# Idle matmuls ahead of the feed-forward tiles, and one matmul in place of a transpose and a spread

### Which function is being tuned?

```python
x = x + attention(mix(x, cond_weights[tok]))
y = mix(x, cond2_weights[tok])                         # 1024 x 512
in_scale  = max(max(abs(y)), 1e-12) / 448              # one number for the whole tensor
a   = fp8_e4m3(clip(y / in_scale)) * in_scale
f   = a @ (fp8_e4m3(qweight) * weight_scale).T + bias
out_scale = max(max(abs(f)), 1e-12) / 448              # again one number
x = x + clip(f / out_scale) * out_scale
```

### What does the change do?

Three things are edited, all on PE and DVE in the tail, with a smaller constant table at the start.

- **Spreading the largest value.** The weights of one float32 matmul are the column `col` repeated 128 times, its moving operand is the identity. Every partition of the result then holds all 128 values, and DVE reduces each of them to the same largest value, which it writes back to `col`. The transpose, the reduction of one row, the second matmul, the tile `row` and the ones in `cst` go away.
- **Idle matmuls around the first spread.** `hold_clock` issues matmuls of 128x512 whose results nobody reads: 3 before `spread_max(0)` and 15 behind it, into bank 2.
- **Idle matmuls ahead of the tiles.** For each of tiles 1 to 7, 3 more stand before the bias matmul, into the tile's own bank, 21 in all.

```diff
-C_COS, ..., C_IDENT, C_TRI, C_ONE = 0, 32, 64, 68, 100, 104, 232, 264
-C_WIDTH = C_ONE + P
+C_COS, ..., C_IDENT, C_TRI = 0, 32, 64, 68, 100, 104, 232
+C_WIDTH = C_TRI + T
...
-                pe.transpose(ps[0:1, 0:P], col[:, 4 * n:4 * n + 1], ident).then_inc(tail_mm, 1)
-                pe.wait_ge(tail_vec, 5 * n + 2)
-                pe.matmul(ps[:, P:P + 1], cst[0:1, C_ONE:C_ONE + P], row[0:1, n:n + 1],
+                pe.matmul(ps[:, 0:P], col[:, 4 * n:4 * n + 1].broadcast_to([P, P]), ident,
                           start=True, stop=True).then_inc(tail_mm, 1)
+            def hold_clock(dst, count):
+                for _ in range(count):
+                    pe.matmul(dst, w8[:, 0, 0:P], w8[:, 0, :], start=True, stop=True)
+            hold_clock(bank[2][:], 3)
             spread_max(0)
+            hold_clock(bank[2][:], 15)
...
                 else:
+                    hold_clock(bank[t][:], 3)
                     pe.matmul(bank[t][:], ones_r[:], bias_parts, start=True, stop=False)
...
-                dve.wait_ge(tail_mm, 2 * n + 1)
-                dve.tensor_reduce(row[0:1, n:n + 1], ps[0:1, 0:P], AX_X, ALU.max).then_inc(tail_vec, 1)
-                dve.wait_ge(tail_mm, 2 * n + 2)
-                return ps[:, P:P + 1]
+                dve.wait_ge(tail_mm, n + 1)
+                dve.tensor_reduce(col[:, 4 * n:4 * n + 1], ps[:, 0:P], AX_X, ALU.max).then_inc(tail_vec, 1)
+                dve.wait_ge(tail_vec, 5 * n + 2)
+                return col[:, 4 * n:4 * n + 1]
```

More of the change, by code:

```diff
@@ L35 @@
 LEAST = 1.5 * 2.0 ** 14
-C_COS, C_SIN, C_SVAL, C_CSEL, C_BLOCK, C_IDENT, C_TRI, C_ONE = 0, 32, 64, 68, 100, 104, 232, 264
-C_WIDTH = C_ONE + P
+C_COS, C_SIN, C_SVAL, C_CSEL, C_BLOCK, C_IDENT, C_TRI = 0, 32, 64, 68, 100, 104, 232
+C_WIDTH = C_TRI + T
 V_LATE = 4
@@ L70, in constant_table @@
     table[:, C_TRI:C_TRI + T] = np.where(np.arange(T)[None, :] > part[:, None] % T, MASKED, 0.0)
-    table[0, C_ONE:C_ONE + P] = 1.0
     return table
@@ L123, in build @@
         col = sb("col", [P, 12])
-        row = sb("row", [1, 4])
         ones_r = sb("ones_r", [BIAS_ROWS, P], F32R)
```

### Where does the old version spend its time?

One profiled execution on the slowest core, in us unless ns is written; L12 is line 12 of the kernel. 1 busy time (PEld: TensorE's weight loads), 2 busy tenths in 40 slices (PEclk: granted clock), 3 DMA queues, 4 the chain that ended last, 5 costly groups with the idle time before them and its releaser, 6 DMA issues.

```text
span 548.4 us, 8842 instructions
## 1 busy us (share of the span) xinstructions
PE 519.4 (95%) x3244; PEld 414.9 (76%) x3244; DVE 353.9 (65%) x536; ACT 212.3 (39%) x372; POOL 232.1 (42%) x184
## 2 busy tenths in 40 slices
PE   4999999999999999999999999999999999999680
PEld 2987888888888888888888888888888888887420
DVE  5538255666676667666766676667566756675697
ACT  2514214342534263416341634253516251612524
POOL 4426422642664266426632673267326732610002
PEclk9899999999999999999999999999999999999875
DMA  7540500020012011201020202020202000000004
GB/s 250 178 154 0 173 2 1 1 97 1 16 64 96 0 32 44 96 0 52 24 96 0 73 3 96 0 76 2 93 0 76 5 1 0 2 1 0 2 0 153
DMA packets 18046, 26.88 MB, mean 49 GB/s; under 512 B 1995, under 2 KB 6219, under 8 KB 18028
## 3 DMA queue, kind: packets, MB, share of 16 engines
q1 hardware_dynamic: 18028, 26.63, 14.4%
HBM read 24.53 MB, written 2.10 MB: 49 GB/s over the span
## 4 chain that ended last, share of the span: by engine, by line
PE 90%; DVE 7%; issue 1%; DMA 1%; SPq 0%; ACT 0%; DVEq 0%
PE bank L526 27%; PE bank L527 26%; PE bank L528 26%; PE bank L590 3%; PE bank L577 3%; PE bank L518 1%; PE bank L645 1%; DVE f_max L911 1%; PE bank L506 1%; DVE xacc L964 1%; DVE v_all L959 1%; DMA wsc<-in_L_ffn_weight_scale 1%; DVE w L759 1%; DVE q_cos L212 1%; DVE v_all L906 0%
## 5 line engine op out<-in xcount | busy, mean ns | idle before, releaser
L780 DVE TENSOR_TENSOR q_cos<-bank,cst 128x512 f32<-128x512 f32 x80 | 55.3, 691 | 105.1 <-ACT q_swap L396 105.1
L295 POOL TENSOR_TENSOR q_rot<-q_cos,q_swap 128x512 f32<-128x512 f32 x64 | 82.6, 1291 | 89.1 <-DVE q_swap L782 89.1
L526 PE MATMUL bank<-wo_hi,o_hi 128*128 128x512 f32 x256 | 101.6, 397 | 1.2 <-issue 1.2
L526 PE MATMUL bank<-hT_hi,wq_hi 128*128 128x512 f32 x256 | 101.3, 396 | 0.0
L527 PE MATMUL bank<-wo_lo,o_hi 128*128 128x512 f32 x256 | 99.8, 390 | 0.0
L527 PE MATMUL bank<-hT_lo,wq_hi 128*128 128x512 f32 x256 | 99.8, 390 | 0.0
L528 PE MATMUL bank<-wo_hi,o_lo 128*128 128x512 f32 x256 | 99.6, 389 | 0.0
L528 PE MATMUL bank<-hT_hi,wq_lo 128*128 128x512 f32 x256 | 99.6, 389 | 0.0
L395 ACT ACTIVATE q_swap<-bank 64x512 f32<-64x512 f32 x80 | 47.7, 596 | 132.1 <-PE bank L528 132.1
L825 DVE TENSOR_TENSOR xacc<-xacc,bank 128x512 f32<-128x512 f32 x64 | 43.4, 677 | 42.7 <-PE bank L528 42.5
L274 POOL TENSOR_TENSOR wo_lo<-raw_o,wo_hi 128x512 fp32r<-128x512 f32 x32 | 43.7, 1387 | 58.7 <-ACT wo_hi L385 58.7
(11 more groups left out here) (137 smaller groups left out, 721.5 us busy)
## 6 DMA issues: line engine op xcount, KB each, us to landing
raw_q<-in_L_attn_wq SPq DMA_DIRECT2D x8, 1024.0 KB, 5.6
raw_o<-in_L_attn_wo SPq DMA_DIRECT2D x8, 1024.0 KB, 5.2
xacc<-in_x SPq DMA_DIRECT2D x4, 512.0 KB, 8.0
raw_k<-in_L_attn_wk SPq DMA_DIRECT2D x8, 256.0 KB, 2.7
out<-xacc SPq DMA_DIRECT2D x8, 256.0 KB, 2.0
raw_o<-in_L_attn_wv SPq DMA_DIRECT2D x1, 1024.0 KB, 6.8
raw_q<-in_L_attn_wv SPq DMA_DIRECT2D x1, 1024.0 KB, 6.8
q_rot<-in_L_ffn_qweight SPq DMA_DIRECT2D x1, 1024.0 KB
```

The source lines that it names most:

```text
L295: pool.tensor_tensor(dst, q_cos[b][:], q_swap[b][:], ALU.add).then_inc(rope_done, 1)
L526: pe.matmul(dst, l_hi, r_hi, start=(i == 0), stop=False)
L780: dve.tensor_tensor(by_t(q_cos[b][:]), by_t(q_ps[ITEM_BANK[k]][:]), cos_b, ALU.mult).then_inc(rope_cos, 1)
```

### How long did it take before?

| | |
|---|---|
| runs | 549.91, 550.52, 550.93 us |
| profiled execution | 550.2 us |
| its span, first to last instruction | 548.4 us |
| time around the span | 1.8 us |
| mean granted TensorE clock | 0.974 |
| busy share of the span: PE, DVE, POOL, ACT | 95%, 65%, 42%, 39% |

### What was predicted before the run?

DVE was taken to bound the feed-forward tiles, with half-clock PE in its shadow. Spreads -0.62 and lag +0.22 gave -0.40 us: 549.8 from the profiled 550.2, 550.1 from the median, taken as 550.0 us; range 549.0 to 551.4.

### What happened to the run time?

Change in run time: -0.17%.

| | before | after |
|---|---|---|
| median of 20 runs each | 550.75 us | 549.55 us |
| range | 549.87 to 551.32 | 549.02 to 550.67 |
| ratio | | 0.9983, 95% interval 0.9976 to 0.9990 |
| profiled execution, its span | 550.2, 548.4 | 550.04, 548.2 |

By the ratio the changed kernel is faster by 0.9 us (0.55 to 1.3 by the interval); the medians differ by 1.2. That is clear of noise, within 0.2% and inside the forecast range, but more than the 0.4 us of the sum. The two profiled executions differ by only 0.2 us. Both facts have to be explained.

What follows compares the result with a forecast made beforehand.

Steps and rivals of the forecast that it cites:

- the sum: Whole kernel: -0.62 us for both spreads plus 0.22 for the lag, -0.40 us on the profiled 550.2.
- DVE is the chain of the tiles: Feed-forward tiles: DVE paces them with a 2.14 us period, and PE at half clock runs in its shadow.
- rival A: Tiles: half clock was on the path; strong form near 545.2 us; chance 0.12, nearly all for the weak form.
- The spread: Both spreads in the tail: each takes 0.81 instead of 1.12 us, saving 0.31 each, 0.62 for both.
- The lag at the last tile: Tile 7: with three idle matmuls ahead of each tile PE arrives late, costing about 0.22 us (bounds 0 to 0.84).
- rival C: Tiles at full clock: PE's period passes DVE's 2.14 us and PE becomes the bound; 551.1 to 553 us, chance 0.12.
- The gap and the eighteen: Around the first spread: 3 and 15 idle matmuls cost nothing, ending 0.4 us before the first tile is wanted.
- rival B: Behind the first spread and in the tiles: clock falls despite idle matmuls; 553.8 us, or near 551; chance 0.08.
- The base of the sum: Last tile before the change: PE waits for DVE, ready at 532.29 us, PE starting at 532.35.
- the weak form of rival A: Last tile: in other executions the clock returns a tile later, PE 1.16 us behind; gain about 1.5 us, 549.0.
- The table: Kernel start: `cst` loads 264 instead of 392 columns; taken as 0, at most 0.23 us saved.

### Why the prediction held, and where it missed

- **DVE is the chain of the tiles, and PE's clock there is worth little.** Held. At 1.00 instead of 0.50, DVE's 9.44 us didn't change. The strong form of rival A fell with it. At half clock without idle matmuls, the traces show 0 to 0.70 us of wait for PE, because the stretch was mostly in DVE's shadow. The Trainium skill (TensorE: Matmul & The Clock Gate, section Terms) counts the penalty of a throttled stretch as its time x (1 - K/N), where K/N is the granted share of the clock; as an estimate that makes 4.75 us of the 9.5 in the earlier trace rows. The traces don't agree with that here.
- **The spread.** Right mechanism, mis-sized term: 0.21 and 0.20 us saved, not 0.31 each. The pair of passes takes 0.49 us, not 0.40. L687 was the wrong neighbour: going from one moving column to 128 added 0.11 us to the pair, not the 0.02 that the single passes of L645 and L687 suggested. The bounds (0.27 to 0.75) held it.
- **The lag at the last tile.** Held. The wait is 0.15 to 0.17 us, and without it the tail is 0.22 us shorter, which is the forecast cost. The period was 2.03 to 2.04 as worked out (so rival C fell), and removing work ahead of the last tile took the wait away, as it should.
- **The gap and the eighteen.** They hid as forecast, with the clock at 1.00 (so rival B fell for the change as it stands). They are needed where three stand ahead of each tile: without them that tail is 3.7 us longer. A kernel with neither is 0.47 us longer in the tail (22.65 against 22.18).
- **The base of the sum was the step that failed.** The prediction read "at the last tile it waits for DVE again" as how the kernel runs. It was one execution. In three more profiles of tails with old spreads and no idle matmuls the last `f_largest` waits 0.70, 0.46 and 0.50 us, and the tails are 23.18, 22.90 and 22.93 us instead of 22.38. So holding the clock removes 0.47 us on the mean of the four and pays 0.22 back. I gave this 0.12 as the weak form of rival A, and priced it at 1.16 us. It is the usual case in the profiles, at 0.52 to 0.80 us.
- **The sum with measured terms.** Spreads 0.41, PE's lateness at the last tile 0.47 - 0.22 = 0.25: 0.66 us, the difference of the mean tails (22.85 and 22.19). That is inside the measured 0.55 to 1.3 us. What lies between 0.66 and the 0.94 of the ratio wasn't traced; the start, which varies by up to 2.5 us from one execution to the next, could make it.
- **Luck.** The forecast of 0.40 us came as near as it did because two misses offset each other in part: the spreads were taken 0.21 us too high, and the 0.47 us of PE's lateness was left out.
- **Why the two profiled executions differ by only 0.2 us.** That is the difference of their tails (22.38 and 22.18), since the one before had no wait. It ran 0.55 us below the median of its 20 runs, the one after 0.5 above.
- **The table.** Worth nothing, as taken.

The Trainium skill (TensorE: Matmul & The Clock Gate, section Part 1) says that the number of slow matmuls at the start differs between runs of one kernel ("the same kernel measures 6, 11, or 14 cold-MMs"). The tail varies in the same way in these traces: the clock came back 13.9 us into it in one profile of the kernel before and 16.7 in another. Read in time, that sentence was reason to doubt a sum that rested on 0.04 us of slack in one execution.

### What carries over to other kernels?

A slow clock costs only where something waits for PE, so look for the engine that waits before paying for idle matmuls: here they brought 0.25 us in a stretch that DVE paces. At the start, where PE is alone on the chain, they took 1.4 to 2.1 us out of it by the profiles, and about 1.1 us off the time. Where a stage ends in a tie between two engines, one profile isn't enough; take two or three of the unchanged kernel and see whether the tie is luck. Fillers must fit twice, into the slack of each period and into the last period, where nothing behind can absorb them.

### What was not expected of the hardware?

- **The clock's return varies within one kernel**: at 13.9, 16.2 and 16.7 us into the tail in three profiles of the kernel before, with the same work each time. It stayed at 0.50 for 10.2, 13.7 and 13.7 us.
- **The start varies more than anything the change touches.** DVE's first operation on loaded data waits for a load of 0.5 KB, and started at 6.04, 6.22 and 8.55 us in three profiles of the kernel before. In all 14 profiles it lies between 6.04 and 8.57, with no sign that the smaller table makes it earlier (6.04 to 8.55 with the large table, 6.64 to 8.57 with the small).
- **Idle matmuls that run at half clock cost more than the half clock itself**: with the ones ahead of the tiles alone, the clock stayed at 0.50 for 10.2 us, no longer than without any. But a tile then took PE 3.83 us instead of 2.55, and the kernel was 5 us slower.
